# Graph network of three relational convolutions: the next layer's root product moved into its first sums, and one tile of 32 instead of 64 fetched row by row

### What is the reference?

```python
def rgcn_conv(x, src, dst, etype, W, root, bias):
    xw = jnp.einsum('nd,rdo->rno', x, W)
    seg = etype * n + dst
    counts = jax.ops.segment_sum(jnp.ones(src.shape, dtype=x.dtype), seg, num_segments=r * n)
    norm = 1.0 / jnp.maximum(counts[seg], 1.0)
    msg = xw[etype, src] * norm[:, None]
    agg = jax.ops.segment_sum(msg, dst, num_segments=n)
    return agg + x @ root + bias
...
    res = x @ res_w + res_b
    h = jax.nn.relu(rgcn_conv(x, src, dst, edge_type, W1, root1, b1))
    h = res + jax.nn.relu(h)
    h = jax.nn.relu(rgcn_conv(h, src, dst, edge_type, W2, root2, b2))
    h = res + jax.nn.relu(h)
    h = jax.nn.relu(rgcn_conv(h, src, dst, edge_type, W3, root3, b3))
    h = res + jax.nn.relu(h)
...
    x = _layernorm(x + _L1_gnn_ref(...), axis=-1)
```

### What was edited?

Layers two and three no longer load, transpose and multiply their own blocks. Instead, when a block of layer n is finished, it is multiplied by the root matrix of layer n+1, and ScalarE writes the product plus bias into that layer's running sums, which were zeros before. The spell becomes 8 groups long: one tile of 32 is fetched by rows, eight rows a step on each of the two queues. The row numbers of a step lie in a cell of 64 bytes, eight for SyncE and eight for ScalarE.

```diff
...
     TILES = GROUPS * GROUP
-    SPELL = 16
-    FAR_GROUP = 12
+    SPELL = 8
+    FAR_GROUP = SPELL - SLOTS
     FAR_START = FAR_GROUP + 1
...
     FAR_SLOTS = (0,)
-    FAR_ROWS = P // SPELL
-    HALF_ROWS = FAR_ROWS // 2
-    assert GROUPS % SPELL == 0 and FAR_GROUP % SLOTS == 0 and (FAR_TILES * SPELL + FAR_GROUP + 1) * GROUP * P <= E
+    FAR_SP, FAR_ACT = 8, 8
+    FAR_CELLS = 16
+    assert FAR_GROUP % SLOTS == 0 and (FAR_TILES * SPELL + FAR_GROUP + 1) * GROUP * P <= E
+    assert max(FAR_SP, FAR_ACT) <= FAR_CELLS // 2 and SPELL * FAR_SP + SPELL * FAR_ACT >= P
     BLOCKS = -(-(TILES + GROUP * SLOTS) // P)
...
-            def take(shape, dt=F32, parts=P):
+            def take(shape, dt=F32, parts=P, align=1):
+                at[0] += -at[0] % align
                 n = 1
...
                 body(FAR_TILES * (SPELL // SLOTS) + b, FAR_SLOTS if b == far_body else ())
+            for i in range((FAR_TILES + 1) * (SPELL // SLOTS), GROUPS // SLOTS):
+                body(i)
...
         far = take([P])
-        far_idx = take([FAR_TILES + 1, P], I32, 1)
+        far_idx = take([FAR_TILES + 1, SPELL, FAR_CELLS], I32, 1, 16)
         LEAD = 4
...
             root_here = root_all[:, layer * P:(layer + 1) * P]
+            root_next = None if final else root_all[:, (layer + 1) * P:(layer + 2) * P]
+            FEWER = 0 if first else 6
             END = 13 if final else 12
...
-            def far_rows(issuer, engine, s, k, half):
+            def far_rows(issuer, engine, s, k):
                 at, m = far_tile(s, k)
-                if m is not None:
-
+                if m is None:
+                    return
+                cell, first_row, n = (0, at * FAR_SP, FAR_SP) if engine == SP else (
+                    FAR_CELLS // 2, SPELL * FAR_SP + at * FAR_ACT, FAR_ACT)
+                n = min(n, P - first_row)
+                if n > 0:
                     if isinstance(s, int) and at == 0 and m == 1:
-                        issuer.wait_ge(far_known, 32)
+                        issuer.wait_ge(far_known, 64)
                     _, nodes = nc.values_load_multi_w_load_instructions(
-                        far_idx[0:1, bass.ds(m, 1), at * FAR_ROWS + half * HALF_ROWS:at * FAR_ROWS + (half + 1) * HALF_ROWS], engines=[engine], min_val=0, max_val=N - 1,
+                        far_idx[0:1, bass.ds(m, 1), at, cell:cell + n], engines=[engine], min_val=0, max_val=N - 1,
                         skip_runtime_bounds_check_because="an edge's source is a node")
...
                     for r, v in enumerate(nodes):
-                        e = at * FAR_ROWS + half * HALF_ROWS + r
-                        issuer.dma_start(far[e:e + 1, :], table[bass.ds(v, 1), :]).then_inc(far_landed, 16)
+                        issuer.dma_start(far[first_row + r:first_row + r + 1, :], table[bass.ds(v, 1), :]).then_inc(far_landed, 16)
+
+            def load_far_indices(sp):
+
+                whole, spell = FAR_TILES * SPELL * GROUP * P, FAR_GROUP * GROUP * P
+                for cell, at, n in ((0, spell, FAR_SP), (FAR_CELLS // 2, spell + SPELL * FAR_SP, FAR_ACT)):
+                    sp.dma_start(far_idx[:, 0:FAR_TILES, :, cell:cell + n],
+                                 src[0:whole].rearrange("(a m e) -> a m e", a=1, m=FAR_TILES)[:, :, at:at + SPELL * n]
+                                 .rearrange("a m (q r) -> a m q r", r=n)).then_inc(far_known, 16)
+                    sp.dma_start(far_idx[:, FAR_TILES, :, cell:cell + n],
+                                 src[whole + at:whole + at + SPELL * n].rearrange("(a q r) -> a q r", a=1, r=n)
+                                 ).then_inc(far_known, 16)
...
                             if isinstance(s, int) and s == 0:
-                                whole = FAR_TILES * SPELL * GROUP * P
-                                at = FAR_GROUP * GROUP * P
-                                sp.dma_start(far_idx[:, 0:FAR_TILES, :], src[0:whole].rearrange("(a m e) -> a m e", a=1, m=FAR_TILES)
-                                             [:, :, at:at + P]).then_inc(far_known, 16)
-                                sp.dma_start(far_idx[:, FAR_TILES, :], src[whole + at:whole + at + P].rearrange("(a e) -> a e", a=1)
-                                             ).then_inc(far_known, 16)
-                            far_rows(sp, SP, s, k, 0)
-                        if paired(s, k, 2):
+                                load_far_indices(sp)
+                            far_rows(sp, SP, s, k)
+                        if first and paired(s, k, 2):
                             q, _ = ring16(s, k, 2)
...
                             b = pair_base(SP, s - END)
-                            sp.wait_ge(ln_done if final else cluster_copied, s - END + 2 if final else s - 4)
+                            sp.wait_ge(ln_done if final else cluster_copied, s - END + 2 if final else s - 4 - FEWER)
                             if later(s, END + 2):
...
                                          h_rows[:, q, :]).then_inc(rows_stored[q], 16)
-                    run_steps(sp, step, GROUPS, END, *((SLOTS, LEAD) if first else (SPELL, 1, 1)))
+                    run_steps(sp, step, GROUPS, END, *((SLOTS, LEAD) if first else (SPELL, 2, 1)))
                     for q in range(2):
...
                                         pe.wait_ge(row_landed[t], 16 * (u + 1) if isinstance(m, int) and not m else
-                                                   16 * (m * own + u + 2) if isinstance(m, int) else (s - k) * own + 16 * (u + 2))
+                                                   16 * (m * own + u + 2) if isinstance(m, int) else m * (16 * own) + 16 * (u + 2))
                                 last = nc.tensor.matmul(banks[c][:, t * P:(t + 1) * P], rows[:, slot * GROUP + t, :],
...
                             last.then_inc(window_done, 2)
-                        if k % 2 == 1 and later(s, 3) and (paired(s, k, 3) or paired(s, k, 5) or paired(s, k, 9)):
-
-
-                            if later(s, 5):
-                                pe.wait_ge(cluster_copied, s - 3)
-                            if paired(s, k, 5):
+                        if k % 2 == 1 and (first and (paired(s, k, 3) or paired(s, k, 5)) or paired(s, k, 9)):
+
+
+                            if later(s, 5 + FEWER):
+                                pe.wait_ge(cluster_copied, s - 3 - FEWER)
+                            if first and paired(s, k, 5):
                                 q, _ = ring16(s, k, 5)
-                                last = nc.tensor.matmul(banks[3][:, 0:P], root_here, before_t[:, q, :], start=True, stop=True,
-                                                        skip_group_check=True)
-                                if first:
-                                    last = nc.tensor.matmul(banks[3][:, P:2 * P], resw_sb[:, :], before_t[:, q, :], start=False,
-                                                            stop=True, skip_group_check=True)
+                                nc.tensor.matmul(banks[3][:, 0:P], root_here, before_t[:, q, :], start=True, stop=True,
+                                                 skip_group_check=True)
+                                last = nc.tensor.matmul(banks[3][:, P:2 * P], resw_sb[:, :], before_t[:, q, :], start=False,
+                                                        stop=True, skip_group_check=True)
                             if paired(s, k, 9):
...
                                 pe.wait_ge(h_ready, s - 7)
+                                if not final:
+                                    nc.tensor.matmul(banks[3][:, 2 * P:3 * P], root_next, h_t[:, q, :],
+                                                     start=not (first and paired(s, k, 5)), stop=True, skip_group_check=True)
                                 last = nc.tensor.transpose(banks[2][:, P:2 * P], h_t[:, q, :], ident[:, :])
-                            if paired(s, k, 3):
+                            if first and paired(s, k, 3):
                                 q, landed_before = ring16(s, k, 3)
...
                             last.then_inc(cluster_done, 2)
-                    run_steps(pe, step, GROUPS, 9, *((SLOTS, LEAD) if first else (SPELL, 1, 1)))
+                    run_steps(pe, step, GROUPS, 9, *((SLOTS, LEAD) if first else (SPELL, 2, 1)))
                     tables_pe(pe, windows)
...
                 def _(act):
-                    if not final:
-                        nc.scalar.activation(next_sums[:, :], ident[:, None, :].to_broadcast([P, NP // P, P]), ACT.Copy, scale=0.0)
-
...
                         if not first and active(s, 0, GROUPS):
-                            far_rows(act, ACTE, s, k, 1)
+                            far_rows(act, ACTE, s, k)
                         if active(s, 3, GROUPS):
...
                                            ).then_inc(z_copied, 1)
-                        if k % 2 == 0 and later(s, 4) and (paired(s, k, 4) or paired(s, k, 6) or paired(s, k, 10)):
-
-
```

(47 more changed lines are left out.)

### What did one profiled run look like?

One profiled execution on the slowest core, in us unless ns is written; L12 is line 12 of the kernel. 1 busy time (PEld: TensorE's weight loads), 2 busy tenths in 40 slices (PEclk: granted clock), 3 DMA queues, 4 the chain that ended last, 5 costly groups with the idle time before them and its releaser, 6 DMA issues. The chain is left out here.

```text
span 4353.8 us, 103839 instructions
## 1 busy us (share of the span) xinstructions
PE 3212.8 (74%) x18290; PEld 2648.7 (61%) x18290; DVE 2689.6 (62%) x10870; ACT 1497.6 (34%) x4322; POOL 3184.2 (73%) x3374
## 2 busy tenths in 40 slices
PE   5888888888667777777767776777766676777766
PEld 4656556665456666666656665666655666666655
DVE  5888887888766666666654444444444565555555
ACT  4766776666522222222221211212121222222222
POOL 5777777777377777777767777777776777777775
PEclk7887887778778787787877778777787778777787
DMA  6333333333222222222222222222222222222222
GB/s 172 99 98 98 98 95 97 99 97 98 59 67 70 70 70 69 69 70 69 69 59 66 67 68 66 67 68 66 67 68 60 72 75 73 75 72 74 74 72 63
DMA packets 372990, 337.76 MB, mean 78 GB/s; under 512 B 168547, under 2 KB 305737, under 8 KB 372810
## 3 DMA queue, kind: packets, MB, share of 16 engines
q0 software_dynamic: 105600, 216.24, 19.2%
q1 hardware_dynamic: 262760, 118.37, 10.4%
q10 hardware_dynamic: 4450, 1.48, 0.1%
HBM read 303.22 MB, written 32.45 MB: 77 GB/s over the span
## 5 line engine op out<-in xcount | busy, mean ns | idle before, releaser
L781 POOL DMA_INDIRECT rows<-h_tab,idx_stage x2469 | 2343.7, 949 | 798.8 <-issue 667.2
L1341 PE MATMUL bank<-arena,rows 128*128 128x128 f32 x4992 | 1093.8, 333 | 868.8 <-DMA rows<-h_tab,idx_stage 793.1
L1341 PEld LDWEIGHTS bank<-arena,rows 128*128 128x128 f32 x4992 | 789.1, 215 | 1127.7 <-DMA rows<-h_tab,idx_stage 953.2
L1363 PE MATMUL bank<-arena,w_all 128*128 128x128 f32 x4992 | 995.1, 383 | 3.0 <-ACT arena L1411 3.0
L781 POOL DMA_INDIRECT rows<-q_tab,idx_stage x831 | 795.5, 957 | 259.4 <-issue 234.1
L810 ACT CAST idx_stage<-src_c 128x4 int32 (+1 forms) x832 | 159.0, 191 | 2339.5 <-PE bank L1341 1895.8
L1363 PEld LDWEIGHTS bank<-arena,w_all 128*128 128x128 f32 x4992 | 952.3, 293 | 7.6 <-ACT arena L1411 3.1
L1517 DVE TENSOR_TENSOR acc<-acc,bank 128x16 f32 x2496 | 430.0, 172 | 622.9 <-PE bank L1363 346.0
L1498 DVE TENSOR_SCALAR arena<-iota_row,arena 128x128 f32<-128x128 f32 x1664 | 486.2, 369 | 15.2
L1411 ACT COPY arena<-bank 128x512 f32<-128x512 f32 x624 | 360.8, 578 | 0.1
L912 PE MATMUL bank<-ident,rows 128*128 128x128 f32 x832 | 205.8, 327 | 151.3 <-DMA rows<-q_tab,idx_stage 131.9
(11 more groups left out here) (204 smaller groups left out, 3840.7 us busy)
## 6 DMA issues: line engine op xcount, KB each, us to landing
rows<-h_tab,idx_stage POOLq DMA_INDIRECT x2469
arena<-reset_tab SPq DMA_DIRECT2D x104, 256.0 KB
arena<-h_tab SPq DMA_DIRECT2D x416, 64.0 KB
arena<-h_tab SPq DMA_DIRECT2D x1536, 0.5 KB
arena<-h_tab ACTq DMA_DIRECT2D x1536, 0.5 KB
h_tab<-arena SPq DMA_DIRECT2D x209, 64.0 KB, 2.1
p_ring<-p_tab SPq DMA_DIRECT2D x832, 12.0 KB
arena<-fac_tab SPq DMA_DIRECT2D x832, 0.8 KB
```

The costliest lines, as they stand in the source:

```text
L781: pool.indirect_dma_start(rows[0:n, t, :], None, table, bass.IndirectOffsetOnAxis(ap=idx_stage[0:n, t:t + 1], axis=0)).then_inc(row_landed ...
L1341: last = nc.tensor.matmul(banks[c][:, t * P:(t + 1) * P], rows[:, slot * GROUP + t, :], onehot[:, c, t, :], start=(t == 0), stop=True, ski ...
L1363: last = nc.tensor.matmul(banks[4 + q][:, 0:2 * GROUP * WINDOW].rearrange("p (t n) -> p t n", n=WINDOW), w_here[:, r * P:(r + 1) * P], z_s ...
```

### What were the times without the change?

| | before |
|---|---|
| time, median of three runs (lowest, highest) | 4355.0 us (4353.4, 4357.6) |
| the profiled execution's own time; its span | 4355.4 us; 4353.8 us |
| PE matmul busy | 3212.8 us (74%) |
| PE weight load busy | 2648.7 us (61%) |
| DVE busy | 2689.6 us (62%) |
| ACT busy | 1497.6 us (34%) |
| POOL busy | 3184.2 us (73%) |
| gathers from the layers' tables (L781) | 2469, 2343.7 us busy |
| row transfers into `far` (L1260) | 1536 on SyncE's queue, 1536 on ScalarE's |

### What was expected?

GpSimd was taken to bound all three sweeps before; after, ScalarE's stream adds +220 us in the third and +10 to +70 in the second, with 0.3 us a pair for the third's load: together +290, 4640 us, range 4500 to 4780.

### Faster or slower?

Slower: a run takes 2.4% more time than it did.

| | before | after |
|---|---|---|
| time, median (lowest, highest) | 4356.3 us (4353.4, 4360.4), four runs | 4460.1 us (4458.1, 4463.8), four runs |
| ratio | | 1.0241, 95% interval 1.0228 to 1.0253: slower |
| profiled execution's own span | 4353.8 us | 4462.1 us |

The second and the third relational sweep can be cut at GpSimd's first gather of each, which waits 16 to 18 us for the first indices. These are the timelines of GpSimd at those gathers (start us, us, engine, line, operation, idle before and its releaser); the kernel before first, the one after second.

The account below looks back on a forecast made before the run.

Parts of the forecast that it names:

- GpSimd is the limit of the kernel before: All three sweeps: GpSimd bounds them, a pair of steps with 8 gathers taking 9.98 us.
- 26 gathers of 1.25 us: Last two sweeps: 13 gathers fewer in each; 32 us would go were GpSimd still the limit.
- the forecast of the third sweep: Third sweep: ScalarE's pair takes 12.2 us against 9.98, +220 us, plus 0.3 us a pair for the longer load.
- four more transfers a step: ScalarE's queue: eight row transfers a step instead of four, 0.40 us each, 3.2 us more a pair.
- the load of the row numbers: ScalarE's queue: loading eight numbers instead of four may add up to 0.8 us a step; 0.3 us a pair counted in the third sweep.
- the longer stream and the longer load: Second sweep: extra transfers, shorter spell and load use ScalarE's idle 3.4 us a pair; 10.1 to 10.7 us, +10 to +70 us.
- the far tile's landing: Third sweep, ScalarE's pair: about 0.3 us added for the far tile's landing, an estimate.
- what the folded root product is worth: Last two sweeps: nothing for TensorE and VectorE; ScalarE's copy and bias activation going take off 0.4 us a pair.
- The strongest way to the other side: ScalarE's issue overlaps its waits, GpSimd stays the limit, only 26 gathers show: 4323 us; faster by over 0.2% given 0.08.

### Why was the prediction right in direction and too high in size?

The kernel became 2.4% slower, 4460.1 us against 4356.3. The forecast was 4640 us, range 4500 to 4780: slower, by nearly three times the measured loss.

**The main cause.** In the third sweep ScalarE's instruction stream became longer than GpSimd's. ScalarE stages the indices that GpSimd waits for, in the same stream in which it issues row transfers at 0.39 us each; the change doubles these to eight a step. A pair of steps took 11.15 us on average, where GpSimd needs 9.7, and the sweep grew from 1050.2 to 1168.3 us. With the rows put back to four a step on one tile of 64, the rest of the change kept, the kernel took 4359.0 us, 1.0005 of the time before. With SyncE's row transfers left out of that sweep it stayed at 4464.4 us, so it was ScalarE's stream and not the other queue or the DMA engines. With ScalarE's wait of 1.5 us a pair for VectorE's variance moved off its path it fell to 4404.7 us. With both together it was 4327.4 us, and no gather waited longer than the 0.3 us that lie ahead of every one.

**Right: GpSimd is the limit of the kernel before, and 26 gathers of 1.25 us, 32 us, are what the change can give.** 4327.4 us in the run with both queues relieved is 29 us below the time before; in the change the second sweep lost 12.7 us for its 13 gathers. One slip made the forecast of the third sweep 15 us lower: the prediction set ScalarE's stream against eight gathers a pair, 9.98 us, where the kernel before issues 7.875, 9.83 us.

**Right: four more transfers a step cost about 3.2 us a pair, and in the third sweep there is no room for them.** Eight transfers hold the queue for 3.09 us, four for 1.58, which makes 3.0 us a pair.

**Wrong, and this made most of the size: the load of the row numbers.** The prediction kept the load at its old cost and added for eight numbers instead of four, 0.3 us a pair in the third sweep. The change made it shorter. From the bank's copy to the first transfer the median is 0.96 us with eight numbers in an aligned cell, against 1.28 us with four at 24 bytes off; from the square root to the first transfer it is 0.98 against 1.35. That is 0.7 us less a pair instead of 0.3 more, 1.0 us a pair, or some 100 of the 132 us by which the third sweep was put too high (+250 forecast, +118 measured). In the second sweep, forecast at +10 to +70 us for the longer stream and the longer load, it was no longer than before either: from the bank's copy to the first transfer the medians of a pair's two steps are 0.98 and 1.55 us, against 1.28 and 1.43. With 9.7 us a pair the stream just fits into GpSimd's pace, and 12.7 us were gained. The diff had the cause in it, the rounding up of the address to 16 words; the prediction read the old gap as the price of the load wherever the numbers lie.

**That the forecast missed by no more is partly luck.** With the cells moved back by 24 bytes and nothing else changed the kernel took 4921.8 us, 462 us more than the change and above the range. With the cells off the rise from four numbers to eight is 0.88 us a step (1.28 to 2.16), close to the "up to 0.8 us" that the prediction named, but its sum used 0.3 us a pair, where 1.8 would have been due.

**Not shown by any row: the far tile's landing, 0.3 us a pair.** No run has this term in the third sweep of the change. ScalarE never waits for the far tile there, and SyncE's queue even waits for ScalarE, 42.8 us in 900. The landing shows, as waits of up to 6.3 us, once ScalarE is the faster of the two queues. This term is some 30 us, and the transfers (3.2 forecast, 3.0 measured) some 17. With the 100 for the load and the slip of 15 the other way they make up the 132; smaller terms at the ends of the sweep were not traced.

**Incomplete: what the folded root product is worth.** The prediction put it at nothing for TensorE and VectorE, which end no wait of GpSimd, and at 0.4 us a pair for ScalarE. It left out SyncE, whose queue loses a block load and the register for its address. With the eight rows but without the fold the kernel took 4585.1 us, 125 us more than the change, 83 of them in the second sweep, where one pair of SyncE's steps takes 11.2 us and ScalarE waited 97.8 us in 800 for its rows.

**The strongest way to the other side** was that ScalarE's issue overlaps what it waits for, 4323 us. In 1000 us of the third sweep 176 of 177 casts that stage the indices follow the last of eight transfers by at most 0.3 us, which rules it out.

### What carries over to other kernels?

An engine at 33% busy, and at 16% in the sweep that it holds up (157.8 of 1000 us), can have a full instruction stream: transfers, register loads and waits on others do not count as busy, so add up its timeline over one period before giving it more to issue, and do so for every queue, since the next limit (SyncE, 10.6 us a pair) lay only 5% behind the first. Row numbers that are loaded into registers belong in aligned cells before their number is raised: 24 bytes cost this kernel 462 us. A change with three parts may hold one that pays for another: with four rows a step the fold and the aligned cells gave nothing, and beside the longer list of transfers the fold is worth 125 us.

### What did the runs show of the hardware?

From the start of the bank's copy to the first transfer, with the load of the row numbers from SBUF into ScalarE's registers between them, 0.67 us passed for four numbers and 0.96 us for eight in aligned cells, and 1.28 and 2.16 us in cells 24 bytes further (medians of some 90 steps each in the third sweep): 0.07 against 0.22 us a number. Counted from the start of the buffer that holds them, ScalarE's aligned cells begin at multiples of 32 bytes and the slow ones 24 bytes behind such a multiple. In the kernel before ScalarE's four numbers fill 16 bytes and the next step's lie 32 bytes further, so at most every second cell can cross a line of 64 bytes; yet the steps of both kinds were slow, 1.28 and 1.35 us against 0.67 and 0.75 with aligned cells (the second of each counted from the square root). So crossing such a line is not what costs; which multiple suffices was not tried. The Trainium skill, page "DMA: Bandwidth & Descriptors", section "Latency and other measured facts", puts a floor of about 600 ns under such a load. The aligned four, 0.67 us, are near it, and this case agrees as far as an interval can show it that holds more than the load.

One transfer of a single row of 512 bytes held the issuing queue for 0.39 us (3.09 us for eight on ScalarE, 3.15 on SyncE), and ScalarE's eight took 3.09 us with SyncE's rows left out too. The same page of the Trainium skill, section "Issuing engines are not separate DMA queues", says that initiating on several engines only saves "the time on the sequencer it takes to initiate the DMA, which is usually small relative to the DMA itself". This case agrees on both: in the run with the later square root the last rows were issued by 3813.35 us and ScalarE's copy, which waited for them, began at 3814.82, 1.5 us later, against 0.39 us for the issue of one. But the issues of a queue add up, here to all that counted: taking 1600 transfers from one queue changed nothing (4464.4 us) while the other was the full one.
